# A step matrix turned on the matrix engine instead of read turned, in an 8-core graph stack

### What does this kernel compute?

```python
h = einsum('bnd,ed->bne', x, fc_in_w) + fc_in_b
alph = sigmoid(alpha_train)[:, None]
w_eff = w * clip(d, 0, 1) @ w.T
dt = 1 / 8
def euler_step(h):
    ax = einsum('nm,bmd->bnd', adj_mx, h)
    return h + dt * (alph * 0.5 * (ax - h) + h @ w_eff - h + x0)
h = 8 times euler_step(h)
...
x = layernorm(x + h)          # then layers 1, 2, 3
```

### What does the change do?

The broadcast row `crow`, the matrix `MT` and the four subtractions on GpSimd are gone. `adj` is loaded first, the batch inputs are issued once the second row tile is there, and `adjT` (now used only for the degrees of layer 1) comes behind them as one transfer. `Mn` is turned tile by tile on TensorE into four PSUM banks (`m_turn`); ScalarE rounds the high parts from there, and VectorE subtracts all eight low parts. The last power of `w_eff` follows the turns, and the input layer's products follow the first two row blocks of M squared, whose three parts are now ordered part by part. Row sums on ScalarE are split around the bias copies.

```diff
...
@@ -290,7 +286,7 @@
             t_lo t_cp t_bm t_bmc k_hi k_lo k_agg k_cp k_w0 k_h1 k_z k_zh k_zl k_h2 k_h3 lw_b
             ld_x3c z_tc z_sum z_tr z_st z_ag z_ve z_rs z_nb z_ap y_ap st_out""".split()
         s = {n: sem(n) for n in S_NAMES}
-        ld_adj, ld_adjt = ([sem(f"{n}{t}") for t in range(NT)] for n in ("ld_adj", "ld_adjt"))
+        ld_adj = [sem(f"ld_adj{t}") for t in range(NT)]
         ld_x, ld_xt = ([sem(f"{n}{u}") for u in range(2)] for n in ("ld_x", "ld_xt"))
         lstm = {n: [sem(f"lstm_{n}{u}") for u in range(2)]
@@ -338,7 +334,7 @@
             return p >= 2 and st > 0
-        POWERBANK, FCBANK, BIASBANK = (0, 1, 2, 6), (3, 4), (1, 2)
+        POWERBANK, FCBANK, BIASBANK, TURNBANK = (6, 6, 6, 1), (3, 4), (1, 2), (2, 4, 7, 0)
         def fc_power(k):
@@ -346,7 +342,7 @@
         def b_power(k):
-            return ps[:, BIASBANK[(k - 1) // 4], (k - 1) % 4 * P:((k - 1) % 4 + 1) * P] if k else ps[:, 7, 0:P]
+            return ps[:, BIASBANK[(k - 1) // 4], (k - 1) % 4 * P:((k - 1) % 4 + 1) * P] if k else ps[:, 0, P:2 * P]
         def part_bank(n, t):
@@ -364,10 +360,8 @@
         def _(sp):
             sp.dma_start(first, ins["first"]).then_inc(s["ld_w"], 16)
-            sp.dma_start(crow, ins["L0_gnn_alpha_train"].partition_broadcast(P)).then_inc(s["ld_row"], 16)
-            for tile, name, loaded in ((adjT, "adjT", ld_adjt), (adj, "adj", ld_adj)):
-                for t in range(NT):
-                    sp.dma_start(tile[:, t, :], ins[name][t * P:(t + 1) * P, :]).then_inc(loaded[t], 16)
+            for t in range(NT):
+                sp.dma_start(adj[:, t, :], ins["adj"][t * P:(t + 1) * P, :]).then_inc(ld_adj[t], 16)
             def load_x(n):
@@ -375,8 +369,10 @@
                 sp.dma_start(xs[:, u, :, :], ins["x"][n].rearrange("(t p) d -> p t d", p=P)).then_inc(ld_x[u], 16)
                 sp.dma_start(xsT[:, u, :], ins["xT"][n]).then_inc(ld_xt[u], 16)
+            sp.wait_ge(ld_adj[1], 16)
             load_x(0)
             load_x(1)
+            sp.dma_start(adjT[:, :, :], ins["adjT"].rearrange("(t p) m -> p t m", p=P)).then_inc(s["ld_adjt"], 16)
             sp.dma_start(later, ins["later"]).then_inc(s["ld_late"], 16)
             sp.dma_start(kept[:, :], ins["kept"]).then_inc(s["ld_late"], 16)
             for n in range(2, B):
@@ -432,14 +428,6 @@
                 pool.tensor_tensor(out_v, ve_v, e, ALU.pow).then_inc(s_rs, 1)
-            for t in range(NT - 1):
-                pool.wait_ge(s["m_hi"], t + 1)
-                pool.tensor_tensor(Ml[:, 0, t, :], MT[:, t, :], Mh[:, 0, t, :].bitcast(F32), ALU.subtract)\
-                    .then_inc(s["m_lo"], 1)
-            pool.wait_ge(s["mn_hi"], 1)
-            pool.tensor_tensor(Mnl[:, 0, :], Mn[:, 0, :], Mnh[:, 0, :].bitcast(F32), ALU.subtract)\
-                .then_inc(s["mn_lo"], 1)
-
             pool.wait_ge(s["d_deg"], 3)
             pool.tensor_tensor(dg[:, 5, :], dg[:, 4, :], mhalf[:, 0:4], ALU.pow).then_inc(s["d_inv"], 1)
@@ -496,29 +484,23 @@
             act.wait_ge(s["ld_w"], 16)
             act.activation(sig, alpha_c, ACT.Sigmoid).then_inc(s["m_sig"], 1)
-            act.wait_ge(s["ld_row"], 16)
-            act.activation(crow, crow, ACT.Sigmoid).then_inc(s["m_sig"], 1)
-
-            for k, (a, z) in enumerate(((0, 1), (1, 2), (2, 4))):
-                act.wait_ge(s["p_pe"], k + 1)
-                copy(Wp[:, a * P:z * P], ps[:, POWERBANK[k], 0:(z - a) * P], "p_act")
             for t in range(NT):
-                act.wait_ge(s["m_t"], 2 * (t + 1))
-                copy(Mh[:, 0, t, :], MT[:, t, :], "m_hi")
+                if t < 3:
+                    a, z = ((0, 1), (1, 2), (2, 4))[t]
+                    act.wait_ge(s["p_pe"], t + 1)
+                    copy(Wp[:, a * P:z * P], ps[:, POWERBANK[t], 0:(z - a) * P], "p_act")
+                act.wait_ge(s["m_row"], t + 1)
+                copy(Mnh[:, t, :], Mn[:, t, :], "mn_hi")
+
+            for t in range(NT):
+                act.wait_ge(s["m_tr"], NT * (NT - 1) + t + 1)
+                copy(Mh[:, 0, t, :], ps[:, TURNBANK[t], :], "m_hi")
             act.wait_ge(s["p_pe"], 4)
             copy(Wp[:, 4 * P:], ps[:, POWERBANK[3], :], "p_act")
-            for t in range(NT):
-                act.wait_ge(s["m_row"], t + 1)
-                copy(Mnh[:, t, :], Mn[:, t, :], "mn_hi")
             act.wait_ge(ld_x[0], 16)
             copy(xh[:, 0, :, :], xs[:, 0, :, :], "x_hi")
-
-            act.wait_ge(s["e_mm"], 2)
-            for i in range(EI):
-                copy(Eb[i % BABY][:, i // BABY * P:(i // BABY + 1) * P], b_power(STEPS - i), "e_b",
-                     scale=float(comb(STEPS, i)))
             act.wait_ge(s["mn_lo"], NT)
             for t in range(NT):
@@ -530,12 +512,23 @@
                 act.wait_ge(s["m_mm"], NT * (q - 1) + t + 1)
                 copy(Mh[:, q, t, :], ps[:, m_bank(q, t), :], "m_hi")
-            for t in range(NT):
+            def row_sum(k):
+
+                return act.activation(adj[:, k, :], adj[:, k, :], ACT.Copy, accum_out=dg[:, 0, k:k + 1])
+
+            for t in range(2):
                 power_hi(1, t)
-                if t == 0:
-                    for k in range(NT):
-                        sums = act.activation(adj[:, k, :], adj[:, k, :], ACT.Copy, accum_out=dg[:, 0, k:k + 1])
-                    sums.then_inc(s["d_row"], 1)
+            for k in range(2):
+                row_sum(k)
+
+            act.wait_ge(s["e_mm"], 2)
+            for i in (EI - 1, *range(EI - 1)):
+                copy(Eb[i % BABY][:, i // BABY * P:(i // BABY + 1) * P], b_power(STEPS - i), "e_b",
+                     scale=float(comb(STEPS, i)))
+            row_sum(2)
+            row_sum(3).then_inc(s["d_row"], 1)
+            for t in range(2, NT):
+                power_hi(1, t)
             act.wait_ge(s["ld_late"], 32)
             copy(w1h[:, :], w1t, "w1_hi")
@@ -800,22 +793,12 @@
             dve.tensor_scalar(cdt, sig, 0.5 * DT, None, ALU.mult).then_inc(s["m_c"], 1)
             dve.wait_ge(s["m_c"], 1)
             dve.tensor_scalar(dgm, cdt, -1.0, 1.0 - DT, ALU.mult, ALU.add).then_inc(s["m_c"], 1)
-            dve.wait_ge(s["m_sig"], 2)
-            dve.tensor_scalar(crow, crow, 0.5 * DT, None, ALU.mult).then_inc(s["m_c"], 1)
             dve.wait_ge(s["c_ident"], 2)
             dve.tensor_scalar(idt, ident[:, :], DT, None, ALU.mult).then_inc(s["m_c"], 1)
             dve.tensor_scalar(idt1, ident[:, :], 1.0 + DT, None, ALU.mult).then_inc(s["m_c"], 1)
-            dve.wait_ge(s["m_c"], 3)
-            for t in range(NT):
-                blk = MT[:, t, t * P:(t + 1) * P]
-                dve.wait_ge(ld_adjt[t], 16)
-                dve.tensor_tensor(MT[:, t, :], adjT[:, t, :], crow, ALU.mult).then_inc(s["m_t"], 1)
-                dve.wait_ge(s["m_t"], 2 * t + 1)
-                dve.scalar_tensor_tensor(blk, ident[:, :], dgm[:, t:t + 1], blk, ALU.mult, ALU.add)\
-                   .then_inc(s["m_t"], 1)
-
+            dve.wait_ge(s["m_c"], 2)
             for t in range(NT):
                 blk = Mn[:, t, t * P:(t + 1) * P]
                 dve.wait_ge(ld_adj[t], 16)
@@ -824,18 +807,19 @@
                 dve.scalar_tensor_tensor(blk, ident[:, :], dgm[:, t:t + 1], blk, ALU.mult, ALU.add)\
                    .then_inc(s["m_row"], 1)
-            dve.wait_ge(s["m_hi"], NT)
-            sub(Mh[:, 0, NT - 1, :], Ml[:, 0, NT - 1, :], MT[:, NT - 1, :], "m_lo")
-            for t in range(1, NT):
+            for t in range(NT):
                 dve.wait_ge(s["mn_hi"], t + 1)
                 sub(Mnh[:, t, :], Mnl[:, t, :], Mn[:, t, :], "mn_lo")
+            for t in range(NT):
+                dve.wait_ge(s["m_hi"], t + 1)
+                sub(Mh[:, 0, t, :], Ml[:, 0, t, :], ps[:, TURNBANK[t], :], "m_lo")
             dve.wait_ge(s["x_hi"], 1)
             sub(xh[:, 0, :, :], xl[:, 0, :, :], xs[:, 0, :, :], "x_lo")
             dve.wait_ge(s["p_act"], 4)
-            dve.wait_ge(s["m_c"], 5)
+            dve.wait_ge(s["m_c"], 4)
             def power_lo(q, t):
@@ -851,6 +835,7 @@
                 if j == STEPS // 2:
                     power_lo(1, 0)
+                    power_lo(1, 1)
                 for i in range(STEPS - j):
                     if j > 1:
@@ -869,9 +854,11 @@
                     dve.scalar_tensor_tensor(coefficient(i), fc_power(STEPS - i), float(comb(STEPS, i)), base,
                                              ALU.mult, ALU.add).then_inc(s["e_sum"], 1)
                 else:
+
+                    dve.wait_ge(s["e_b"], 1)
                     dve.tensor_copy(coefficient(i), fc_power(0)).then_inc(s["e_sum"], 1)
-            for t in range(1, NT):
+            for t in range(2, NT):
                 power_lo(1, t)
             dve.wait_ge(s["u_mm"], 1)
@@ -909,6 +896,7 @@
             def degrees():
+                dve.wait_ge(s["ld_adjt"], 16)
                 dve.tensor_reduce(dg[:, 3, :], adjT[:, :, :], AX.X, ALU.add).then_inc(s["d_deg"], 1)
                 for t in range(NT):
```

(89 more changed lines are left out.)

### What did one profiled run look like?

One profiled execution on the slowest core, in us unless ns is written; L12 is line 12 of the kernel. 1 busy time (PEld: TensorE's weight loads), 2 busy tenths in 40 slices (PEclk: granted clock), 3 DMA queues, 4 the chain that ended last, 5 costly groups with the idle time before them and its releaser, 6 DMA issues.

```text
span 518.6 us, 6455 instructions; the slowest of 8 cores (516.3 to 518.6 us)
## 1 busy us (share of the span) xinstructions
PE 495.3 (96%) x2310; PEld 404.7 (78%) x2310; DVE 298.5 (58%) x789; ACT 220.6 (43%) x454; POOL 43.2 (8%) x74
## 2 busy tenths in 40 slices
PE   2799999999999999999999999999999999999995
PEld 1488999989889899898998987888874445766884
DVE  3969745445474444564545668766667355623565
ACT  3662222212142322352122514676658845246764
POOL 0400000000030000200001201100001001200004
PEclk9899999999999999999999999999999999999999
DMA  7301111201101101011000000014003000010001
GB/s 235 91 2 40 42 40 42 66 16 40 42 0 42 40 2 59 24 40 42 0 2 0 1 0 2 1 23 140 1 1 94 7 1 1 2 41 1 0 1 41
DMA packets 15536, 16.43 MB, mean 32 GB/s; under 512 B 1168, under 2 KB 11024, under 8 KB 15504
## 3 DMA queue, kind: packets, MB, share of 16 engines
q1 hardware_dynamic: 15504, 16.02, 10.3%
HBM read 14.97 MB, written 0.52 MB: 30 GB/s over the span
## 4 chain that ended last, share of the span: by engine, by line
PE 86%; DVE 6%; ACT 3%; DMA 1%; POOL 1%; issue 1%; POOLq 0%; SPq 0%; DVEq 0%
PE banks L1369 16%; PE banks L1368 16%; PE banks L1367 16%; PE banks L1470 6%; PE banks L1472 5%; PE banks L1471 5%; PE banks L1578 5%; PE banks L1710 5%; PE banks L1394 5%; ACT wide L755 2%; DMA Cb<-in_L_gnn_alpha_train 1%; PE banks L1618 1%; PE banks L1362 1%; PE banks L1735 1%; DVE Mn L824 1%
## 5 line engine op out<-in xcount | busy, mean ns | idle before, releaser
L1369 PE MATMUL banks<-Eh,Vl 128*128 128x384 f32 x192 | 64.3, 335 | 0.0
L1367 PE MATMUL banks<-Eh,Vh 128*128 128x384 f32 x192 | 64.3, 335 | 0.0
L1368 PE MATMUL banks<-El,Vh 128*128 128x384 f32 x192 | 64.2, 335 | 0.0
L1369 PE MATMUL banks<-Mh,xl 128*128 128x512 f32 x128 | 50.1, 391 | 0.0
L1367 PE MATMUL banks<-Mh,xh 128*128 128x512 f32 x128 | 50.1, 391 | 0.0
L1368 PE MATMUL banks<-Ml,xh 128*128 128x512 f32 x128 | 50.0, 391 | 0.0
L969 DVE TENSOR_TENSOR S<-banks,Cb 128x256 f32<-128x256 f32 x64 | 27.1, 423 | 37.4 <-PE banks L1369 37.4
L494 ACT ACTIVATE S2h<-S 128x512 fp32r<-128x512 f32 (+1 forms) x19 | 10.7, 565 | 80.5 <-DVE xn L971 80.5
L551 ACT ACTIVATE xn<-xn,znm,zrs 128x128 f32<-128x128 f32 x64 | 26.4, 483 | 34.5 <-DVE znm L944 34.5
L494 ACT ACTIVATE Vh<-banks 128x512 fp32r<-128x512 f32 x32 | 19.2, 599 | 45.5 <-PE banks L1369 45.5
L774 DVE TENSOR_TENSOR Vl<-banks,Vh 128x512 fp32r<-128x512 f32 x32 | 22.1, 691 | 27.8 <-ACT Vh L494 27.8
(11 more groups left out here) (242 smaller groups left out, 1068.3 us busy)
## 6 DMA issues: line engine op xcount, KB each, us to landing
xs<-in_x SPq DMA_DIRECT2D x16, 256.0 KB, 2.7
xsT<-in_xT SPq DMA_DIRECT2D x16, 256.0 KB, 3.0
LW<-in_lw SPq DMA_DIRECT2D x4, 512.0 KB, 7.5
adjT<-in_adjT SPq DMA_DIRECT2D x4, 256.0 KB, 7.6
adj_rows<-in_adj SPq DMA_DIRECT2D x4, 256.0 KB, 7.8
adjm<-in_adj SPq DMA_DIRECT2D x1, 1024.0 KB, 6.8
spare<-xn SPq DMA_DIRECT2D x16, 32.0 KB, 1.9
early<-in_later SPq DMA_DIRECT2D x1, 384.0 KB, 6.5
```

The costliest lines, as they stand in the source:

```text
L1367: pe.matmul(dst, lh, rh, start=(k == 0), stop=False)
L1368: pe.matmul(dst, lh, rl, start=False, stop=False)
L1369: mm = pe.matmul(dst, ll, rh, start=False, stop=(k == len(pairs) - 1))
```

### What were the times without the change?

| | before |
|---|---|
| time, median of 3 runs | 520.2 us (519.76 to 526.94) |
| the profiled execution: time, span of its slowest core | 520.43 us, 518.6 us |
| spans of the 8 cores | 516.3 to 518.6 us |
| TensorE matmul busy | 495.3 us (96%) |
| VectorE, ScalarE, GpSimd busy | 298.5, 220.6, 43.2 us |
| share of the chain that ended last: TensorE, VectorE, ScalarE | 86%, 6%, 3% |

### What was predicted before the run?

The way to the first matmul of M squared was taken to bound the kernel; 10.5 + 12.8 + 4.3 + 1 put the batch loop at 28.6 us, 5.5 to 7 us earlier, giving 514.0 us (510.5 to 518.0).

### Did it help?

Faster: a run takes 1.1% less time than it did.

The changed kernel takes 514.65 us (514.04 to 521.82) beside 520.31 us for the kernel before on the same chip, a ratio of 0.9891 with a 95% interval of 0.9878 to 0.9905: about 5.7 us less. In the execution of 521.82 us two cores of one die showed a mean clock of 0.965 and took 519.5 and 519.9 us; ratios here leave such executions out. The profiled execution took 514.48 us, with 512.4 us on its slowest core (511.2 to 512.4 us over the cores). TensorE's matmuls are as long as before (495.3 us), in a shorter span.

The account below looks back on a forecast made before the run.

Parts of the forecast that it names:

- the way to M squared: Set-up before the first matmul of M squared: said to bound the kernel; batch loop to start 5.5 to 7 us earlier.
- Nothing behind has slack to swallow it: From 60 us on, TensorE is busy 434.42 of 440.00 us, so the set-up's gain should move the end by as much.
- The sum: Start of the batch loop: 10.5 + 12.8 + 4.3 + 1 = 28.6 us, or 27 us if the clock holds.
- M squared was put at 10.5 us: Start of M squared: last row tile near 7 us, scaled near 8.5 us, then turned, then one power of w.
- one tile's 1.05 us: Turning the last row tile on TensorE after its scaling: four small fp32 matmuls, 1.05 us.
- its old 12.77 us: Matmuls of M squared on TensorE: the same 12.77 us as before, part of it at the lower clock.
- The input layer was put at 4.3 us: Input layer's products added to TensorE's path: four wide ones at 0.94 us and two small ones, about 4.3 us.
- the 1 us of waits: Allowance on TensorE's path, named after the eight low parts on VectorE, ready near 14 us: 1 us.
- its better case: Clock holds during the set-up: the batch loop starts at 27 us.
- the way to slower: Lower clock through TensorE's first 24 products and input layer, plus 5 us waits: loop near 36 us, 522 us; chance 0.04 slower.
- VectorE's eight subtractions: Eight low parts on VectorE at 0.69 us each: 5.5 us, ready near 14 us while the high parts' products run.

### Why was the prediction right?

The main cause: M squared starts 9.4 us earlier, at 11.86 us and not at 21.27 us, and TensorE has little room behind it (before, it was busy 434.42 of 440 us from 60 us on), so the end moves too. Before, the product waited for VectorE, which could begin only when the slow broadcast row had landed and been prepared (9.71 us) and then built two matrices until 20.5 us. Four steps of that build ran beside GpSimd and took 5.1 us on the chain, where their like took 1.5 us without it. After, one matrix is built as it lands, and TensorE turns it. Of the 9.4 us, 3.9 us go to the input layer's products, which now stand between the halves of M squared, and M squared itself is 1.4 us shorter: 6.9 us for the batch loop.

That the gain rests on the early landing was tested. With the new kernel unchanged but for the turned matrix, which nothing in the set-up reads, loaded ahead of the plain one, the first tile landed at 11.66 us instead of 5.55 us on the slowest core, and the whole gain was gone: 1.0011 of the time before, beside 0.9891 with the change. In the old kernel the same order cost no wait on the slowest core, as VectorE was still building the first matrix when the second came.

- **Where the gain lies.** The prediction put it into the way to M squared, handed on to the end almost whole. It forecast 514.0 us (510.5 to 518.0), within 2%; the time is 514.65 us. The batch loop starts at 27.15 us and not at 34.04 us, 6.9 us earlier, where 5.5 to 7 us were forecast.
- **Nothing behind has slack to swallow it: nearly.** The shift stood at 6.9 us until 386 us. It lost 0.3 us at the batch-norm statistics and 0.35 us more before the last layer, where the chain runs through other engines, and 6.2 us was left at the end of the slowest profiled cores. Why these two places gave time back was not tested.
- **The sum came out near its lower end, with terms that missed both ways.** It put the batch loop at 28.6 us, or 27 us with a held clock. M squared was put at 10.5 us and starts at 11.86 us: the last tile's scaling ends at 9.19 us and not at 8.5 us, and the turns of the last three tiles stand in a row of 2.37 us that ends at 11.00 us, where one tile's 1.05 us was counted behind the scaling. M squared was given its old 12.77 us, with part of it at the lower clock; it takes 5.95 + 5.46 = 11.41 us at 1.00. That these two errors of 1.4 us cancel is luck. The input layer was put at 4.3 us and takes 3.88 us, and of the 1 us of waits about half came, inside the first half of M squared (5.95 us beside 5.46 us). 11.86 + 11.41 + 3.88 is 27.15 us.
- **The clock.** The prediction allowed for a held clock as its better case, and for a low one through the start, with 5 us of waits, as the way to slower; the better case came. Before, TensorE stood still from 18.65 to 21.27 us; its granted clock was 0.50 (1.2 GHz) from 23 to 25 us and 0.62 in the mean from 21.2 to 25.7 us on the slowest core. After, it has turns, powers and products to do from 6.6 us on, and the granted clock is 1.00 (2.4 GHz) on every core from 3 to 60 us. With the old gap filled by extra matmuls M squared took 10.90 us and not 12.77 us, so the low clock had cost about 1.9 us; in the new kernel 1.4 us of that is left, behind the half microsecond of waits. The filled gap kept every core at full clock, but the time stayed at 1.0002: on the slowest core the fillers ended at 22.05 us, when M squared could have started at 21.39 us.
- **What the prediction left out: GpSimd.** It counted VectorE's eight subtractions and did not see that the four on GpSimd had been slowing VectorE's build. A small build step took 0.35 us alone and 1.23 us while GpSimd subtracted, a large one 0.48 and 1.49 us. Moving those four alone in the old kernel gained 0.53%, 2.7 us, the kept clock included; giving four back to GpSimd in the new one cost 2.3 us, part of it because a power of `w_eff` on TensorE took 1.71 us instead of 0.86 us on four cores. The Trainium skill's page "SBUF — State Buffer", section "Who interferes with whom", says that VectorE and GpSimd share one pair of SBUF ports under an exclusive lock, that a VectorE instruction with two SBUF inputs contends with a GpSimd instruction that reads SBUF, and that in VectorE's two-port modes whoever issues first has the pair for its whole instruction. The trace agrees: GpSimd's three subtractions, from 12.67 us on, end at 14.40, 15.68 and 17.08 us, and the VectorE steps beside them end at 14.54, 15.96 and 17.22 us, 0.1 to 0.3 us behind.
- **How the parts add up.** With the broadcast gone alone the old kernel gained 1.9 us, with the low parts on VectorE alone 2.7 us, with both 3.6 us. That is less than the sum, in part because one core showed a lower mean clock in three of its six executions (the other three gained about 4.2 us), and because the next wait is then the landing of the second matrix (its first tile at 11.89 us). The change's 5.7 us include that one too. How the rest, 1.5 to 2.1 us, divides between the spared load, the spared build and the input layer's new place stays open: the turn with the input layer left ahead of M squared was not tried, since the PSUM banks of those products hold the turned matrix until its low parts are taken.
- **The order of loads.** The Trainium skill's page "DMA: Bandwidth & Descriptors", section "Queues, rings and completion order", says that each DMA engine consumes the descriptors of a ring in their order. The trace agrees: a tile of adj issued behind 1 MB of adjT landed 6.1 us later, with nothing in the set-up reading adjT.

### What carries over to other kernels?

Ask what has to land before the engine that is hardly idle afterwards can begin, and put those bytes first in the queue; here 6.1 us of landing were 6.2 us of run time, more than the whole gain of the change. When a short instruction shows two very different durations in one trace, look at what ran beside it before counting its work: here, moving a helper's work onto the busy engine was faster than sharing it. And judge by the slowest core: holding the clock on all eight cores lowered the mean core by 0.4 us and left the time as it was, because the slowest core, in the traced execution, was then one whose broadcast row came late.

### What did the hardware show that was not expected?

- The low clock is not the same on all cores of one program. In the profiled execution of the kernel before, two cores kept their clock and ended 1.3 to 2.3 us before the six others. TensorE had stood 1.90 and 2.21 us ahead of M squared on these two, and 2.33 to 2.77 us on the six:

```profile
core 3: 516.3 us, clock 0.998
core 4: 516.5 us, clock 0.998
core 5: 518.6 us, clock 0.995
```

In the 16 executions of that kernel beside which its changed versions were timed, cores with a mean clock of at most 0.9965 had spans of 517.3 us in the mean and the others 516.0 us.

- A row broadcast to 128 partitions, 256 KB written, was 7.15 us from issue to landing on the slowest core (5.9 to 6.6 us on the seven others), beside 4.38 us in the kernel after for the first adj tile of the same size at nearly the same place in the queue.
- Turning a 512x512 fp32 matrix cost TensorE 1.11 + 2.37 = 3.48 us for 16 blocks of 128x128, about 0.22 us each.
